# Q's first product run second, and K's intermediate blocks made by adds on VectorE instead of copies on ScalarE

### What is the reference?

```python
def _layernorm(x, axis=-1, eps=1e-5):
    m = jnp.mean(x, axis=axis, keepdims=True)
    v = jnp.var(x, axis=axis, keepdims=True)
    return (x - m) / jnp.sqrt(v + eps)
...
# x: (128, 64, 1024) f32, adj: (128, 64, 64) int32, symmetric with ones on its diagonal
# L0_gnn_weight, L0_gnn_wq, L0_gnn_wk: (1024, 1024) f32
def reference(x, adj, L0_gnn_weight, L0_gnn_wq, L0_gnn_wk):
    def _L0_gnn_ref(feature, graph, weight, wq, wk):
        output = jnp.einsum('bni,io->bno', feature, weight)
        q = jnp.einsum('bni,io->bno', feature, wq)
        k = jnp.einsum('bni,io->bno', feature, wk)
        alpha = jnp.einsum('bno,bmo->bnm', q, k)
        alpha = jnp.maximum(alpha, 0.0) * (graph != 0).astype(alpha.dtype)
        alpha = jax.nn.softmax(alpha, axis=1)
        return jnp.einsum('bnm,bmo->bno', alpha, output)
    x = _layernorm(x + _L0_gnn_ref(x, adj, L0_gnn_weight, L0_gnn_wq, L0_gnn_wk), axis=-1)
    return x
```

### Which lines change?

Q's P1 now runs second and K's P2 third. K's P2 adds onto K's P1 in the same banks, and ScalarE copies P1 before it (into a tile of its own, k_p1) and C11 after it (copy_c11). K's P6 begins its banks anew, so that the banks then hold P6, P6+P7 and P6+P7+P4 without P1; VectorE makes C12's and C22's intermediate values and C21 by adding k_p1 to the bank (full_chunk), and the next product waits for that add. The four VectorE adds of K's C11 and the ScalarE copies after K's P6, P7 and P4 are gone. The loads of Q's A11 go ahead of those of K's A12 and x21, and the split of Q's P1 into parts is done in four chunks where it was one operation, that of K's P2 and x21 in whole blocks where it was in chunks. low_w(K, P6) moves ahead of the loop that makes T3 and T2. Q and V compute as before. Some hunks that only rename semaphores or indices are left out ("...").

```diff
...
@@ -35,7 +35,7 @@
 HI, LO = 0, 1
 
 
-ORDER = [(K, P1), (K, P2), (Q, P1)] + [(K, k) for k in range(P6, P3 + 1)] + [(Q, k) for k in range(P2, P3 + 1)] + \
+ORDER = [(K, P1), (Q, P1), (K, P2)] + [(K, k) for k in range(P6, P3 + 1)] + [(Q, k) for k in range(P2, P3 + 1)] + \
         [(V, k) for k in range(P1, P3 + 1)]
 
 
@@ -76,6 +76,7 @@
                    C22: place("k_c22", BLOCK, f32, area[2]), C21: place("k_c21", BLOCK, f32, area[3])}
 
         k_p1_lo = place("k_p1_lo", BLOCK, f32r, area[1])
+        k_p2_lo = place("k_p2_lo", BLOCK, f32r, area[1])
         q_p1_raw = place("q_p1_raw", BLOCK, f32, 2 * P5 * BLOCK_KIB * KIB)
         q_p1_lo = place("q_p1_lo", BLOCK, f32r, 2 * P5 * BLOCK_KIB * KIB)
         k_s2_lo = place("k_s2_lo", BLOCK, f32r, 2 * P4 * BLOCK_KIB * KIB)
@@ -102,11 +103,13 @@
         OPERAND = {P1: A11, P2: A12, P6: S2, P7: A21, P4: A22, P5: A11, P3: A12}
         LOW_AT = {**OPERAND, P2: LOW12}
 
+        k_p1 = place("k_p1", BLOCK, f32, region[k_at[LOW12]])
+
         def raw_of(w, k):
             return q_p1_raw if (w, k) == (Q, P1) else w_raw[REGION[w][OPERAND[k]]]
 
         def low_of(w, k):
-            elsewhere = {(K, P1): k_p1_lo, (Q, P1): q_p1_lo, (K, P6): k_s2_lo}
+            elsewhere = {(K, P1): k_p1_lo, (K, P2): k_p2_lo, (Q, P1): q_p1_lo, (K, P6): k_s2_lo}
             return elsewhere[w, k] if (w, k) in elsewhere else w_lo[REGION[w][LOW_AT[k]]]
 
         def place_in_order(w, k):
...
@@ -247,11 +252,9 @@
                 cs = slice(part.start, part.stop)
                 sp.dma_start(w_raw[REGION[K][A11]][:, cs, :], weights[K][0, 0, :, cs, :]).then_inc(w_first[0][g], 16)
                 sp.dma_start(x_raw11[:, cs, :], x_t[0, 0, :, cs, :]).then_inc(x_first[0][g], 16)
-            for g, part in enumerate(PARTS[P2]):
-                cs = slice(part.start, part.stop)
-                sp.dma_start(w_raw[REGION[K][A12]][:, cs, :], weights[K][1, 0, :, cs, :]).then_inc(w_first[1][g], 16)
-                sp.dma_start(x_raw21[:, cs, :], x_t[1, 0, :, cs, :]).then_inc(x_first[1][g], 16)
             load_w(Q, A11, q_p1_raw, q_p1_landed)
+            load_w(K, A12, w_raw[REGION[K][A12]], w_first[1][0])
+            sp.dma_start(x_raw21[:, :, :], x_t[1, 0]).then_inc(x_first[1][0], 16)
             load_w(K, A21, w_raw[REGION[K][A21]], w_landed[A21])
             load_w(K, A22, w_raw[REGION[K][A22]], w_landed[A22])
             sp.dma_start(x_raw22[:, :, :], x_t[1, 1]).then_inc(x22_landed, 16)
...
@@ -410,44 +418,38 @@
             pe.wait_ge(idle_set, 1)
             for n in range(WARM):
                 nc.tensor.matmul(psum[:, 7, :2 * P], idle[:, :P], idle[:, :], start=True, stop=True)
-            pe.wait_ge(first_hi[P1], 1)
+            pe.wait_ge(first_hi, 1)
             for n in range(WARM_ON):
                 nc.tensor.matmul(psum[:, 7, :2 * P], idle[:, :P], idle[:, :], start=True, stop=True)
 
 
 
-            def first_step(k, o, c):
-                bank = chain_bank(K, o) if k == P1 else side_bank(K, o)
-                step = passes(K, k, o, c, psum[:, bank, :], c == 0, c == C - 1, True)
-                if c == C - 1:
-                    step.then_inc(prod_done, 1)
-
             for c in range(C):
                 if c == 0:
 
-                    pe.wait_ge(first_hi[P1], both_split(P1, 0))
+                    pe.wait_ge(first_hi, both_split(0))
                     for o in range(C):
                         passes(K, P1, o, 0, psum[:, chain_bank(K, o), :], True, False, True, which=PASSES[:1])
-                pe.wait_ge(first_low[P1], both_split(P1, c))
+                pe.wait_ge(first_low, both_split(c))
                 for o in range(C):
                     if c == 0:
                         passes(K, P1, o, 0, psum[:, chain_bank(K, o), :], False, False, True, which=PASSES[1:])
-                    else:
-                        first_step(P1, o, c)
-            for c in range(C // 2):
-                pe.wait_ge(first_low[P2], both_split(P2, c))
-                for o in range(C):
-                    first_step(P2, o, c)
-            pe.wait_ge(first_low[P2], 2 * C)
-            for o in range(C):
-                for c in range(C // 2, C):
-                    first_step(P2, o, c)
-
-            for w, k in ORDER[2:]:
+                        continue
+                    step = passes(K, P1, o, c, psum[:, chain_bank(K, o), :], False, c == C - 1, True)
+                    if c == C - 1:
+                        step.then_inc(prod_done, 1)
+
+            for w, k in ORDER[1:]:
                 operands(w, k)
                 for o in range(C):
-                    bank = side_bank(w, o) if k == P2 else chain_bank(w, o)
+                    bank = side_bank(w, o) if k == P2 and w > K else chain_bank(w, o)
                     if (w, k) == (Q, P1):
+
+                        pass
+                    elif (w, k) == (K, P2):
+
+                        pe.wait_ge(p1_copied, chunks(K, o))
+                    elif (w, k) == (K, P6):
 
                         pe.wait_ge(c11_ready, chunks(K, o))
                     elif (w, k) == (V, P1):
@@ -465,10 +467,15 @@
                     elif (w, k) == (V, P2):
 
                         pe.wait_ge(c12_ready, chunks(Q, o))
+                    elif w == K and k in (P7, P4, P5):
+
+                        pe.wait_ge({P7: u2_full, P4: u3_full, P5: c21_full}[k], o + 1)
+                    elif k == P6 or k == P3:
+
+                        pe.wait_ge(p1_copied if k == P6 else c22_ready, chunks(w, o))
                     else:
 
-                        pe.wait_ge({P6: p1_copied, P7: u2_copied, P4: u3_copied, P5: c21_ready, P3: c22_ready}[k],
-                                   chunks(w, o))
+                        pe.wait_ge({P7: u2_copied, P4: u3_copied, P5: c21_ready}[k], chunks(w - 1, o))
                     if (w, k) == (V, P3):
                         last_product(o, bank)
                     elif (w, k, o) == (V, P5, C - 1):
...
@@ -485,7 +492,8 @@
                         pe.wait_ge(c11_ready, chunks(Q))
                         score_block(C11, True, False)
                     elif (w, k, o) == (Q, P5, 0):
-                        pe.wait_ge(c21_ready, chunks(Q))
+                        pe.wait_ge(c21_full, C)
+                        pe.wait_ge(c21_ready, chunks(Q - 1))
                         score_block(C21, False, False)
                     elif (w, k, o) == (Q, P3, 0):
                         pe.wait_ge(c22_ready, chunks(Q))
...
@@ -539,14 +547,16 @@
 
                 copy(x_op[k][:, HI, :, :], x_sum[k][:, :, :]).then_inc(x_hi_made, 1)
 
-            for k, a, xr in ((P1, A11, x_raw11), (P2, A12, x_raw21)):
-                for what, c in FIRST_SPLITS[k]:
-                    if what == "w":
-                        act.wait_ge(w_first[k][part_of(k, c)], 16)
-                        copy(w_hi[k][:, c, :], w_raw[REGION[K][a]][:, c, :]).then_inc(first_hi[k], 1)
-                    else:
-                        act.wait_ge(x_first[k][part_of(k, c)], 16)
-                        copy(x_op[k][:, HI, c, :], xr[:, c, :]).then_inc(first_hi[k], 1)
+            for what, c in FIRST_SPLITS:
+                if what == "w":
+                    act.wait_ge(w_first[0][part_of(0, c)], 16)
+                    copy(hi_of(K, P1)[:, c, :], w_raw[REGION[K][A11]][:, c, :]).then_inc(first_hi, 1)
+                else:
+                    act.wait_ge(x_first[0][part_of(0, c)], 16)
+                    copy(x_op[P1][:, HI, c, :], x_raw11[:, c, :]).then_inc(first_hi, 1)
+            act.wait_ge(q_p1_landed, 16)
+            for c in range(C):
+                copy(hi_of(Q, P1)[:, c, :], q_p1_raw[:, c, :]).then_inc(q_p1_hi, 1)
 
             def high_v(b, t):
 
@@ -558,7 +568,13 @@
 
                 for o in range(C):
                     act.wait_ge(prod_done, done(w, k, o))
-                    copy(result[w][b][:, o, :], psum[:, chain_bank(w, o), :]).then_inc(copied, 1)
+                    dst = k_p1 if (w, k) == (K, P1) else result[w][b]
+                    copy(dst[:, o, :], psum[:, chain_bank(w, o), :]).then_inc(copied, 1)
+
+            def copy_c11(o):
+
+                act.wait_ge(prod_done, done(K, P2, o))
+                copy(k_block[C11][:, o, :], psum[:, chain_bank(K, o), :]).then_inc(c11_ready, 1)
 
             def normalise(t):
                 act.wait_ge(shift_ready, t + 1)
@@ -573,8 +589,12 @@
                 if 1 <= n < len(ORDER) - 1:
                     high_w(*ORDER[n + 1])
                 if (w, k) == (Q, P1):
+                    act.wait_ge(x_first[1][0], 16)
+                    copy(x_op[P2][:, HI, :, :], x_raw21[:, :, :]).then_inc(x21_hi, 1)
+                elif (w, k) == (K, P2):
                     for c in range(C):
                         high_t2(c)
+                        copy_c11(c)
                 elif w == K and P6 <= k < P3:
                     high_x(k + 1)
                 if k == P1 and w != Q:
@@ -594,13 +614,10 @@
 
                     if w > K:
```

(101 more changed lines are left out.)

### What did one profiled run look like?

One profiled execution on the slowest core, in us unless ns is written; L12 is line 12 of the kernel. 1 busy time (PEld: TensorE's weight loads), 2 busy tenths in 40 slices (PEclk: granted clock), 3 DMA queues, 4 the chain that ended last, 5 costly groups with the idle time before them and its releaser, 6 DMA issues.

```text
span 266.8 us, 3256 instructions; the slowest of 8 cores (265.9 to 267.7 us)
## 1 busy us (share of the span) xinstructions
PE 258.8 (97%) x1374; PEld 210.9 (79%) x1374; DVE 154.0 (58%) x171; ACT 95.1 (36%) x106; POOL 13.8 (5%) x20
## 2 busy tenths in 40 slices
PE   8999999999999999999999999999999999999990
PEld 6788888888888888888888888888888688778770
DVE  0445999995609749541130546267953707199883
ACT  1549035562755202215153020214043333414432
POOL 0000000000000000000000100000030000027111
PEclk9999999999999999999999999999999999999997
DMA  6999940030413540002130405000351604222736
GB/s 89 249 340 340 364 193 0 2 129 29 157 25 136 167 147 0 2 0 81 79 157 0 160 4 195 0 2 17 140 127 33 157 0 157 77 82 53 223 118 236
DMA packets 5901, 29.81 MB, mean 112 GB/s; under 512 B 768, under 2 KB 896, under 8 KB 3584
## 3 DMA queue, kind: packets, MB, share of 16 engines
q1 hardware_dynamic: 5744, 29.47, 34.2%
q10 hardware_dynamic: 144, 0.16, 0.2%
HBM read 25.43 MB, written 4.19 MB: 111 GB/s over the span
## 4 chain that ended last, share of the span: by engine, by line
PE 92%; DMA 4%; issue 1%; DVE 1%; ACT 0%; POOLq 0%; POOL 0%; SPq 0%; DVEq 0%
PE psum L311 86%; DMA x_raw<-x_t 4%; PE psum L338 3%; PE psum L357 1%; PE psum L371 1%; PE psum L379 1%; DVE v_c L619 0%; ACT rows L566 0%; ACT x_op L509 0%; DVE stats L755 0%; POOLq L52 0%; POOL rstd L938 0%; SPq L248 0%; DVE shift L772 0%; DVE var_eps L767 0%
## 5 line engine op out<-in xcount | busy, mean ns | idle before, releaser
L311 PE MATMUL psum<-x_op,w_hi 128*128 128x512 f32 x448 | 138.5, 390 | 0.5 <-ACT x_op L509 0.5
L311 PEld LDWEIGHTS psum<-x_op,w_hi 128*128 128x128 f32 x448 | 83.8, 188 | 18.4 <-ACT x_op L509 0.9
L622 DVE TENSOR_TENSOR w_lo<-w_raw,w_hi 128x2048 fp32r<-128x2048 f32 (+1 forms) x21 | 41.4, 1985 | 58.1 <-ACT w_hi L509 57.8
L311 PE MATMUL psum<-w_hi,x_op 128*128 128x512 f32 (+1 forms) x240 | 71.5, 382 | 0.0
L311 PE MATMUL psum<-x_op,w_lo 128*128 128x512 f32 x176 | 68.5, 389 | 0.0
L509 ACT ACTIVATE w_hi<-w_raw 128x2048 fp32r<-128x2048 f32 (+1 forms) x26 | 38.9, 1515 | 68.2 <-PE psum L311 40.9
L311 PEld LDWEIGHTS psum<-w_hi,x_op 128*128 128x128 f32 x240 | 44.0, 188 | 11.1 <-issue 3.1
L311 PE MATMUL psum<-w_lo,x_op 128*128 128x512 f32 (+1 forms) x120 | 45.0, 375 | 0.0
L311 PEld LDWEIGHTS psum<-x_op,w_lo 128*128 128x128 f32 x176 | 33.0, 188 | 6.8
L311 PEld LDWEIGHTS psum<-w_lo,x_op 128*128 128x128 f32 x120 | 22.6, 188 | 4.1
L509 ACT ACTIVATE v_c<-psum 128x512 f32<-128x512 f32 x16 | 9.6, 598 | 31.4 <-PE psum L311 31.4
(11 more groups left out here) (59 smaller groups left out, 150.4 us busy)
## 6 DMA issues: line engine op xcount, KB each, us to landing
w_raw<-w_q SPq DMA_DIRECT2D x5, 1024.0 KB, 5.9
w_raw<-w_v SPq DMA_DIRECT2D x5, 1024.0 KB, 5.9
w_raw<-w_k SPq DMA_DIRECT2D x4, 1024.0 KB, 17.4
x_raw<-x_t SPq DMA_DIRECT2D x2, 1024.0 KB, 20.5
rows<-x SPq DMA_DIRECT2D x8, 256.0 KB, 4.3
rows<-x SPq DMA_DIRECT2D x4, 512.0 KB, 5.4
out<-rows SPq DMA_DIRECT2D x8, 256.0 KB, 3.6
out<-rows SPq DMA_DIRECT2D x3, 512.0 KB, 2.8
```

The lines of the kernel that those rows point to most:

```text
L311: step = nc.tensor.matmul(dst[:, cols], left, right, start=first and (wp, xp) == PASSES[0], stop=last and (wp, xp) == PASSES[-1], skip_gro ...
L622: return nc.vector.tensor_tensor(dst, a, b, ALU.subtract)
```

### How fast was the old version?

| | before |
|---|---|
| time, median of 2 runs | 269.22 us (268.83 to 269.62) |
| the profiled execution's own time | 269.68 us |
| its span (slowest core) | 266.8 us |
| TensorE (PE) busy | 258.8 us, 97% |
| VectorE (DVE) busy | 154.0 us, 58% |
| ScalarE (ACT) busy | 95.1 us, 36% |
| share of PE in the chain of work that ended last | 92% |

### Did it help?

Run time stayed within half a per cent, up by 0.41%.

| | before | after |
|---|---|---|
| time, median | 269.31 us | 270.66 us |
| ratio to before, 95% interval | | 1.0041 (1.0031 to 1.0052) |
| profiled execution's own time | 269.68 us | 270.15 us |
| span of its slowest core | 267.7 us | 268.4 us |
| PE busy / DVE busy / ACT busy | 258.8 / 154.0 / 95.1 us | 259.3 / 158.7 / 90.8 us |

The kernel became slower by 0.4%, some 1.1 us (0.0041 x 269.3).

A forecast was written before the change was run, and what follows sets the result against it. TensorE was taken to bound the kernel where the change acts, so only its waits move the end: 269.2 us plus a 1.3 us wait at K's P4 gave 270.5 us, range 269.1 to 272.0 us.

The forecast's parts named there:

- Less ScalarE work buys nothing: Stretch from 50 to 75 us: TensorE busy for all 25.00 us, so less ScalarE work gains nothing by itself.
- Up to K's P6 VectorE comes out about even: VectorE before K's P4: added and removed adds about even, low part of S2 1.1 us sooner, T2 0.8 us later.
- Four adds of 0.6 us delay the low parts of P4: VectorE's queue before K's P4: 63.8 + 0.8 + 4 x 0.6 = 67.0 us for the low part of x.
- TensorE waits 1.3 us at P4: Start of K's P4: possible at about 66.4 us, but VectorE's add of P7's chunk 0 ends at 67.7 us.
- The eight adds behind P4 fit: VectorE before P5's low parts: 5.10 us idle before the change, so eight adds of P7's and P4's chunks fit.
- Strongest way to the other side: Head: Q's P1 needs 1 MB, K's P2 2 MB; if TensorE lacked operands, about 268 us; no separate chance given.

### Why the prediction held, and which of its terms were off

The change is slower by 1.1 us because VectorE, which now makes the adds that took the place of ScalarE's copies, finishes its work for K's product P4 too late: TensorE waits 0.85 to 0.90 us there on all eight cores, where it had none before, and nothing behind gives it back. With only the making of S4 (2.2 us of VectorE work not needed until K's last product) moved behind P4's low parts, the wait is gone, the stretch from the first product to the first score matmul (which stands in Q, behind all products of K) falls from 102.1 to 101.0 us, and the kernel takes 0.9997 (0.9981 to 1.0012) of the time before. The prediction was 270.5 us, with that wait as the whole of the cost; 270.66 us was measured. With 2.2 us more of VectorE work ahead of P4's low parts (T4 subtracted twice) the waits grew from 0.9 to 2.9 us and the ratio to 1.0179 (1.0154 to 1.0204), more than the 1.012 of the waits alone, as the granted clock fell behind them on three cores.

Point by point:

- *Less ScalarE work buys nothing, since TensorE is busy throughout.* Held: ScalarE lost 4.3 us of work (95.1 to 90.8), and no stretch became shorter for it.
- *Up to K's P6 VectorE comes out about even, and the low part of S2, moved ahead of three chunk operations, makes T2 0.8 us later.* The direction held, the size did not: T2 is done 0.2 to 0.4 us later relative to the first product. The sum took the start of ScalarE's high part of S2 (35.10 us) as fixed. But two of the four C11 adds used to stand between S3 and S2 and are gone, so S2 is made sooner and that high part starts at 34.27 us, 0.7 us earlier relative to the first product (22.8 us behind it, against 23.5 on core 3 before). This is the term that was mis-sized. The move alone was sized well: two traces at a lowered clock, with and without it, have it at 0.8 us.
- *Four adds of 0.6 us delay the low parts of P4.* Held: the low part of x for P4 ends 54.9 us behind the first product instead of 52.1 to 52.3, that is 2.6 to 2.8 us later, of which 2.4 us are the adds and the rest T2's delay. The prediction had 3.2 us (0.8 + 2.4).
- *TensorE waits 1.3 us at P4.* Held in place and cause; the profile shows 0.86 us in the slowest core. The smaller delay accounts for it: the low parts were done some 2.6 us before P7 ended (63.8 against 66.4 us on core 3), they now come 2.6 to 2.8 us later, and one add of 0.7 us stands between them and P4, which leaves 0.7 to 0.9 us. The cost is larger than the idle time that is shown. Starts tell why: from 65.87 to 67.12 us are 1.25 us where the normal distance is 0.23, so 1.02 us are lost, and the next two matmuls take 0.54 us from start to start where they take 0.45 otherwise. Together 1.1 us, which is the measured one. Two errors, 0.4 us too much of delay and 0.2 us too little of cost per wait, partly cancelled, so that the forecast came within 0.2 us of the time is in part luck.
- *The eight adds behind P4 fit.* Held: no wait over 0.3 us follows in K, and from the first score to the last attention matmul the kernel takes 147.7 us as before.
- *Strongest way to the other side: TensorE is short of operands in the head and the new order mends it.* There was something in it, though it was not hidden by modelled busy time: the prediction looked at the slowest core only, and four others waited 0.37 to 0.99 us at K's P2 for x21. The new order removes these waits. With the wait at P4 also gone (S4 moved) the kernel is still no faster than before within 0.2%, so what these waits cost is under what the runs can tell. The 268 us of this rival did not come.

What remains open: at the full clock no run put the low part of S2 back or took out the adds alone, so how much of the 0.9 us of wait would stay without the move is not shown. The 0.8 us that the move costs VectorE at the lowered clock is of the size of the wait itself. That VectorE's lateness is the cause does not hang on this.

### What carries over to other kernels?

Moving work from an engine with slack to another costs nothing only if the other has slack at that place: here VectorE was 58% busy over the span of the kernel before, but without a gap over 0.15 us between 36 and 64 us. Before adding to such a queue, look for what stands in it ahead of its need; making S4, 2.2 us of work, some 13 us later paid for the adds. And line traces up at the first product of each core, for all cores: a difference of 0.4% is clear there (102.1 against 101.0 us, to 0.1 us) where the ratio of a few runs is not (0.9994 to 1.0067).

### What did the runs show of the hardware?

The granted clock can differ between chips. On one, the kernel before took 269.86 us, and the changed kernel held 1.00 through K. On another the kernel before took 275.41 us; with only S4 moved it had 0.81 to 0.94 there in several stretches of 10 us, and took 107.2 us from first product to first score on core 3, where the kernel before took 101.0 at 1.00. The Trainium skill's page "TensorE: Matmul & The Clock Gate", Part 1, names a peak-current limiter that takes a whole die to 13/16 of the 2.4 GHz clock. The value agrees (13/16 is 0.81), but here it did not take the die as a whole: in the run on that chip with S4 moved in the changed kernel, core 0 had 0.81 from 100 to 110 us and core 3, on the same die, 1.00.

With T4 subtracted twice, a wait of 2.35 us, some 8 us behind one of 0.57 us, was followed by a granted clock of 0.54 for 3 us on core 4, while core 5 of the same run, with waits of 0.56 and 2.34 us, kept 1.00. A wait of 0.9 us was followed by no fall on any of 16 cores. So a longer wait can cost 1.6 us more than itself, on some cores and not on others; what decides that is not shown.

VectorE's float32 adds and subtractions of two tiles take 0.69 us for 512 columns and 2.29 us for 2048 alone, and 0.60 and 2.20 us from start to start when they follow each other, as the four adds (2.48 us) do. The first pair agrees with the Trainium skill's page "VectorE: DVE Perf Modes", section "The TRN2 errata", whose rule for a float32 tensor_tensor gives 691 and 2291 ns.
